# Heads' outputs of an attention block turned by transposing DMAs on the sync queue

### Which function is being tuned?

```python
x = x + attn(layernorm(x))          # x: [4, 2048, 2048]
x = x + ffn(layernorm(x))

def attn(x):
    lat = rmsnorm(x @ wkv_a_w.T, norm_w)               # 512 columns
    k, v = split(lat @ wkv_b_w.T, 2)                   # 16 heads x 128
    q = x @ wq_w.T + wq_b                              # 16 heads x 128, rope on half of q and k
    scores = einsum('bqhd,bkhd->bhqk', q, k) * scale   # causal
    o = einsum('bhqk,bkhd->bqhd', softmax(scores), v).reshape(B, S, H * DH)
    return o @ out_w.T + out_b

def ffn(x):                                            # weights rounded to fp8
    return (silu(x @ gate.T * gs) * (x @ up.T * us)) @ down.T * ds
```

### What does the change do?

The "O" jobs on TensorE and their ScalarE copies are removed. The sync engine issues one transposing DMA for each head and half in their place, from `ON[qb]` to `OT`, when VectorE has written the half; `d_heads[qb]` counts their completions. VectorE's next write to `ON[qb]`, the output projection and the load of `RES[3]` (whose place overlaps `ON`) wait for that count instead.

```diff
-        if h > 0 and s == 4:
-            put(s, ("O", h - 1, 1))
-        if s == 5:
-            put(s, ("O", h, 0))
...
+    d_heads = [sem("d_heads0"), sem("d_heads1")]
...
+        def turn_heads(h, qb):
+            e.wait_ge(v_on, 4 * h + 2 * qb + 2)
+            e.dma_start_transpose(out=A(OT, h * 1024 + qb * 512, [[16384, 128], [128, 4], [1, 128]]),
+                                  in_=ON[qb][:, :]).then_inc(d_heads[qb], 16)
+
+        for h in range(14):
+            turn_heads(h, 0)
+            turn_heads(h, 1)
+        turn_heads(14, 0)
         for t in range(8):
             if t < 2:
                 e.wait_ge(t_q, count(("Q", 15, 1)))
                 e.wait_ge(t_k, count(("K", 15, 3)))
-            elif t < 4:
+            elif t == 2:
+                turn_heads(14, 1)
+                turn_heads(15, 0)
+                turn_heads(15, 1)
                 e.wait_ge(t_av, 192)
-                e.wait_ge(t_o, 32)
+            elif t == 3:
+                for qb in range(2):
+                    e.wait_ge(d_heads[qb], 256)
...
             if bk == 0 and h > 0:
-                e.wait_ge(t_o, count(("O", h - 1, qb)))
+                e.wait_ge(d_heads[qb], 16 * h)
...
-            elif job[0] == "O":
-                _, h, qb = job
-                e.wait_ge(t_o, count(job))
-                e.activation(OT[:, h * 1024 + qb * 512:h * 1024 + qb * 512 + 512], bankb(ring(job))[:, 0:512],
-                             AFT.Identity).then_inc(s_o, 1)
...
                 if lo == 0 and d == 0:
-                    e.wait_ge(s_o, 29)
+                    e.wait_ge(d_heads[0], 240)
                 for c in range(lo, lo + n):
                     if d == 0 and c == 15:
-                        e.wait_ge(s_o, 31)
+                        e.wait_ge(d_heads[0], 256)
...
-            else:
-                _, h, qb = job
-                e.wait_ge(v_on, 4 * h + 2 * qb + 2)
-                for i in range(4):
-                    mm = e.matmul(bankb(b)[:, i * 128:(i + 1) * 128], ON[qb][:, i * 128:(i + 1) * 128], IDB,
-                                  is_transpose=True, start=(i == 0), stop=(i == 3))
...
                 if t == 4 and d == 0:
-                    e.wait_ge(s_o, 32)
+                    e.wait_ge(d_heads[1], 256)
```

More of the change, by code:

```diff
@@ L75, in first_plan @@
             (v(12), 4), (v(13), 6), (("N", 0), 7), (v(14), 4), (("X", 0), 6), (v(15), 5), (("Y", 0), 7)]
-UNITS = {"Q": 16, "K": 4, "V": 4, "N": 3, "X": 1, "Y": 1, "O": 4, "P": 16}
+UNITS = {"Q": 16, "K": 4, "V": 4, "N": 3, "X": 1, "Y": 1, "P": 16}
 KIND_COUNT = {
@@ L86 @@
     "Y": lambda h: h + 1,
-    "O": lambda h, qb: 2 * h + qb + 1,
     "P": lambda t, d: 4 * t + d + 1,
@@ L276, in build_nc @@
     s_cast = sem("s_cast")
-    s_o = sem("s_o")
     s_exp = sem("s_exp")
@@ L291, in build_nc @@
     t_v = sem("t_v")
-    t_o = sem("t_o")
     t_s = sem("t_s")
@@ L298, in build_nc @@
     t_d = sem("t_d")
-    ENDED = {"T": t_t, "Q": t_q, "K": t_k, "N": t_n, "X": t_x, "Y": t_y, "V": t_v, "O": t_o, "P": t_p}
-    EVICTED = {"T": s_t, "Q": v_q, "K": s_k, "N": v_n, "X": v_x, "Y": v_y, "V": v_v, "O": s_o, "P": v_add}
+    ENDED = {"T": t_t, "Q": t_q, "K": t_k, "N": t_n, "X": t_x, "Y": t_y, "V": t_v, "P": t_p}
+    EVICTED = {"T": s_t, "Q": v_q, "K": s_k, "N": v_n, "X": v_x, "Y": v_y, "V": v_v, "P": v_add}
     PLAN = [head_plan(h) for h in range(16)]
@@ L308, in build_nc @@
                       for job, lo, _ in st if lo == 0]
-    order += [(("P", 0, 2), 6), (("P", 0, 3), 7), (("O", 15, 1), 6)]
+    order += [(("P", 0, 2), 6), (("P", 0, 3), 7)]
     order += [(("T", 16 + t, half), 6 + half) for t in range(8) for half in range(2)]
@@ L666, in vector_prog @@
                         add(job[1], job[2])
-                    elif job[0] != "O":
+                    else:
                         evict(job)
@@ L811, in scalar_prog @@
                     evict(job)
-        evict(("O", 15, 1))
         for t in range(8):
@@ L924, in work @@
                 mm = e.matmul(bank(b, 0, 2), ONEF[0:2, 0:128], DG[0:2, 0:2], start=True, stop=True)
-            elif kind == "P":
+            else:
                 _, t, d = job
                 if lo == 0 and d == 0:
-                    e.wait_ge(s_o, 29)
+                    e.wait_ge(d_heads[0], 240)
                 for c in range(lo, lo + n):
                     if d == 0 and c == 15:
-                        e.wait_ge(s_o, 31)
+                        e.wait_ge(d_heads[0], 256)
                     if d == 0 and c % 4 == 0:
@@ L1033, in tensor_prog @@
         work(("P", 0, 3), 0, 16)
-        work(("O", 15, 1), 0, 4)
         for t in range(1, 8):
```

### What did one profiled run look like?

The page is one execution under the profiler, slowest core; times in us unless marked ns, Lnnn a source line. Parts: engine busy times, 40 slices in busy tenths (PEclk is TensorE's granted clock), DMA queues, the critical chain, the costliest instruction groups (busy, mean ns, idle before and its releaser), DMA issues.

```text
span 1669.5 us, 23252 instructions; the slowest of 8 cores (1663.9 to 1669.5 us)
## 1 busy us (share of the span) xinstructions
PE 1581.0 (95%) x8897; PEld 779.7 (47%) x9034; DVE 477.4 (29%) x1053; ACT 377.7 (23%) x508; POOL 65.9 (4%) x128
## 2 busy tenths in 40 slices
PE   3788999999998999999999999999999999999998
PEld 2544555555555544444444444444444444444444
DVE  5564455445445566111111111111111111111111
ACT  3453555555556311100000000000000000000000
POOL 0000000000000000000000000000000000000000
PEclk9899999999999999999999999999999999999999
DMA  9624325112143772535365646564444091939210
GB/s 301 173 72 77 61 51 96 20 30 33 20 68 65 114 214 89 101 31 45 33 56 47 53 37 54 49 52 38 38 39 38 1 109 55 98 79 106 79 52 29
DMA packets 33099, 117.15 MB, mean 70 GB/s; under 512 B 3744, under 2 KB 6112, under 8 KB 28128
## 3 DMA queue, kind: packets, MB, share of 16 engines
q0 software_dynamic: 17856, 58.73, 35.1%
q1 hardware_dynamic: 15136, 56.93, 10.5%
HBM read 233.08 MB, written 16.78 MB: 150 GB/s over the span
## 4 chain that ended last, share of the span: by engine, by line
PE 89%; DVE 4%; DMA 3%; issue 2%; ACT 1%; SPq 0%; DVEq 0%; ACTq 0%
PE PS L1083 20%; PE PS L1063 20%; PE PS L1069 20%; PE PS L890 7%; PE PS L1045 6%; PE PS L975 3%; PE PS L899 3%; PE PS L909 3%; PE PS L854 3%; PE PS L953 3%; DMA X<-xq 2%; PE PS L835 1%; DMA RES<-xq 1%; PE PS L934 1%; DVE ONa L600 1%
## 5 line engine op out<-in xcount | busy, mean ns | idle before, releaser
L1063 PE MATMUL PS<-X2T,W 128*128 128x512 bf16 x1506 | 344.9, 379 | 2.7 <-DVE RES L644 1.1
L1069 PE MATMUL PS<-X2T,W 128*128 128x512 bf16 x1505 | 344.9, 379 | 1.6
L696 DVE SCALAR_TENSOR_TENSOR FUSE<-PS,CF,SIL 128x512 bf16<-128x512 f32 x96 | 72.1, 751 | 589.8 <-PE PS L1069 581.3
L1063 PEld LDWEIGHTS PS<-X2T,W 128*128 128x128 fp8e4 x1536 | 150.1, 98 | 182.3 <-issue 1.5
L1069 PEld LDWEIGHTS PS<-X2T,W 128*128 128x128 fp8e4 x1536 | 150.3, 98 | 181.2
L771 ACT ACTIVATE P<-PS,NEGB 128x1024 bf16<-128x1024 f32 x192 | 172.3, 900 | 139.6 <-PE PS L953 137.0
L820 ACT ACTIVATE SIL<-PS,CF 128x512 bf16<-128x512 f32 x96 | 65.9, 687 | 584.7 <-PE PS L1063 584.7
L1083 PE MATMUL PS<-WDa,FUSE 128*128 128x512 fp8e4 x768 | 166.1, 379 | 1.2 <-DVE FUSE L696 1.2
L1083 PE MATMUL PS<-WDb,FUSE 128*128 128x512 fp8e4 x768 | 166.1, 379 | 0.0
L890 PE MATMUL PS<-XQT,WQ 128*128 128x512 bf16 x500 | 131.2, 379 | 0.9
L1083 PEld LDWEIGHTS PS<-WDa,FUSE 128*128 128x128 bf16 x768 | 75.0, 98 | 92.1 <-issue 1.7
(11 more groups left out here) (128 smaller groups left out, 1058.0 us busy)
## 6 DMA issues: line engine op xcount, KB each, us to landing
W<-gu POOLq DMA_DIRECT2D x48, 512.0 KB, 9.5
X<-xq SPq DMA_DIRECT2D x8, 1024.0 KB, 10.3
X<-xo SPq DMA_DIRECT2D x8, 1024.0 KB, 5.5
WQ<-wq POOLq DMA_DIRECT2D x16, 512.0 KB, 6.6
WO<-wo POOLq DMA_DIRECT2D x16, 512.0 KB, 10.0
RES<-xq SPq DMA_DIRECT2D x8, 1024.0 KB, 13.9
res_scr<-RES SPq DMA_DIRECT2D x8, 1024.0 KB, 5.5
RB<-res_scr SPq DMA_DIRECT2D x32, 256.0 KB, 4.4
```

The source lines that it names most:

```text
L696: e.scalar_tensor_tensor(FUSE[:, io * 1024 + qb * 512:io * 1024 + qb * 512 + 512], bank(2 * (f % 3) + 1), USC[:, io:io + 1], SIL[f % 3][:, ...
L1063: mm = e.matmul(bank(2 * (f % 3)), W8[io % 4][:, c * 128:(c + 1) * 128], X2T[:, c * 1024 + qb * 512:c * 1024 + qb * 512 + 512], start=(c = ...
L1069: mm = e.matmul(bank(2 * (f % 3) + 1), W8[io % 4][:, 2048 + c * 128:2048 + (c + 1) * 128], X2T[:, c * 1024 + qb * 512:c * 1024 + qb * 512 ...
```

### How long did it take before?

| | before |
|---|---|
| time, median of 3 runs | 1670.07 us (1669.60 to 1670.41) |
| profiled execution: time, span | 1671.04 us, 1669.5 us |
| spans of the 8 cores | 1663.9 to 1669.5 us |
| TensorE busy | 1581.0 us (95%), 8897 matmuls recorded |
| VectorE, ScalarE busy | 477.4 us (29%), 377.7 us (23%) |
| mean granted TensorE clock | 0.995 |
| heads' transposes, first and last | 175.6 and 564.0 us |

### What was expected?

The prediction took TensorE's almost gapless matmuls to set the attention stage's pace. Transposes 7 us plus ONa waits 11 less 1.5 returning gave 16.5 us of gain, all transfers hidden: 1654 us, range 1648 to 1667.

### What happened to the run time?

The edit saved 0.6% of the run time.

| | before | after |
|---|---|---|
| time, median | 1669.84 us (4 runs) | 1660.2 us (1657.86, 1659.73, 1660.69, 1661.36) |
| ratio, 95% interval | | 0.994 (0.9923 to 0.9957) |
| profiled execution: time, span | 1671.04, 1669.5 us | 1659.73, 1658.2 us |
| spans of the 8 cores | 1663.9 to 1669.5 us | 1646.9 to 1658.2 us |
| first projection matmul of head 15 | 534.0 to 539.3 us | 518.2 to 525.3 us |

What follows compares the result with a forecast made beforehand.

Steps and rivals of the forecast that it cites:

- The waits for VectorE's store: Attention stage: TensorE's 11.0 us of waits for ONa before first-half transposes go; 1 to 2 us return, mostly in last head.
- The transposes: Attention stage: removing 128 transposes from TensorE's stream, four holding it some 0.22 us, gains 32 x 0.22 = 7 us.
- All transfers hidden in 14 us or more: Transposing DMAs, 128 KB each, land before their ON buffer is rewritten: 14 us available in late heads, more in earlier ones.
- danger at head 15's transfer: Last head's first-half transfer has about 8 us; at 12 us it would stall 4 us, leaving about 12 us gain.
- The other side: Every head: transposes take some 20 us each, VectorE waits for ON, TensorE behind it; about 1715 us; slower given 0.14.

### Why was the prediction right, and where its sum was off?

The prediction was 1654 us, range 1648 to 1667, by 16.5 us of gain; measured were 1660.2 us and 9.6 us. Faster was right, and the time is in the range, in part by luck, since errors of both signs met. Two terms of the gain were too small by 3 us together, and 10 us were given back in a place that the prediction had declared hidden.

**Main cause of the outcome.** Taking the heads' transposes off TensorE shortened the 16 heads by 20 us: up to the first matmul of the output projection a core needs 360.2 us from its first scores instead of 379.8 us (core 2, its one 2.5 us wait left out). Half of that came back as stalls and a lower clock at the start of the output projection and within it, where the sync queue's transfers met weight loads on the GpSimd queue. With the two meetings taken away (head 14's first half turned by TensorE again, RES[2] loaded ahead of the last transfer) the kernel took 1650.2 us, 20 us less than before.

**The waits for VectorE's store, predicted 11.0 us less 1.5 us.** Right. With the transposes kept on TensorE and only moved between two groups of three matmuls, so that these fill the wait, the old kernel took 1660.4 us instead of 1670.1: 9.7 us.

**The transposes, predicted 7 us as 32 times 0.22 us.** Mis-sized. With 31 of the 32 halves turned by DMA and the stalls taken away the kernel took 1650.2 us, the old one with the waits filled 1660.4; 10.2 us lie between, 0.33 us for each of 31 jobs. The stretch up to the first matmul of the output projection, which has 29 of them, agrees: 370.0 us with the waits filled, 360.0 with all transposes by DMA and no stall, 0.34 us each. The 0.22 us were read at one place of the timeline; the busy time that the profile gives for them, 11.9 us, was nearer. Which part of a job costs the rest was not tried.

**All transfers hidden in 14 us or more.** This step failed, in two ways. First, the deadline: it was read from the next write to the same buffer. For head 14's first half the wait that the change puts ahead of the first matmul of the output projection (`d_heads[0]` at 240, heads 0 to 14) comes sooner, 539.27 us before the change against 543.60 us for that write, and TensorE itself waits there. The prediction looked for danger at head 15's transfer, one deadline later, where none was found: it landed in 3.4 to 4.0 us. Second, the landing: the row taken for it, 4.4 us for 256 KB, is a median of transfers at another time of the kernel. Alone a transfer did land in 2.4 us; head 14's went out 3.5 us behind four weight loads and landed after 11 to 16 us. TensorE waited 2.5 to 6.7 us, and its clock was at half for 3.4 to 10.2 us, of which 2.7 to 6.0 us lay behind the wait.

That the weight loads cause the late landing was shown by moving each suspect. With the last four weight loads held back until it had landed, the transfer took 2.7 us and no core waited for it, but those weights were then late themselves and the kernel took 1657.3 us; with the two RES loads behind it (residual rows, the next in its queue) held back instead, it still took 14.1 us. With this one half turned by TensorE the kernel took 1654.4 us, 5.8 us less than changed. The packets suggest how: while both queues had work, 272 packets of 4 KB and 287 of the transfer's 256 bytes started, as if each small one queued behind a large one. The Trainium skill, "DMA: Bandwidth & Descriptors", section "Queues, rings and completion order", says that each DMA engine goes round its queues packet by packet; the counts of the trace fit that, though it does not name the engine of a packet.

Neither the prediction nor any run looked at the wait itself. It stands ahead of the first of 16 matmuls, while head 14's output is first read by the fifteenth, at 539.25 us on core 0, 15.5 us after the transfer had landed. TensorE waited for data that it did not need yet. What the kernel takes with that wait moved to its reader was not measured.

**What stands behind a transfer.** Not in the prediction at all. The last transfer, head 15's second half, met the feed-forward weights and took 28.0 us on core 0. No matmul waited for it, as forecast, but RES[2], the next load of residual rows behind it in its queue, took 30.7 us. VectorE waited 4.3 to 9.3 us for that on every core, TensorE 0.8 to 2.3 us on the four slowest. With RES[2] ahead of the transfer, and head 14's first half on TensorE, the kernel took 1650.2 us instead of the 1654.4 with that half alone. Whether the place in the queue or the earlier issue did it stays open; in the kernel before, with no transfer ahead but a later issue beside the same weights, the load took 15.6 us.

**The other side, 1715 us by a wait in every head.** It did not come. With a head's time to land, the transfers were never waited for by VectorE on any core; their median landings were 5.3 and 2.4 us for the two halves on core 0.

The account: 1670 less 9.7 (waits) less 10.2 (transposes) plus 4.2 (RES[2]) plus 5.8 (head 14's transfer and the clock behind it) gives 1660. It must, since each term is the difference of two kernels in a row; the independent support is the stretch up to the output projection, which gives 9.9 and 10.0 us for the first two.

### What carries over to other kernels?

Before work moves from a compute engine to a DMA, list for each transfer every wait that names it, not only the one of the next writer of its buffer, and compare each wait with the first instruction that reads the data: a wait that cost nothing while the work was on the engine can cost a stall once it is a transfer. Then list which loads other queues issue shortly ahead of it. Here a transfer of many small packets landed quickly alone and several times later beside large-packet loads. Leaving that one instance on the engine gained 5.8 us; holding the loads back gained 2.9, since they were late themselves. And before a job is removed, see what it waits for: here a reordering within one step gave the same 10 us as the change did.

### What did the runs show of the hardware?

- Waits of 2 us and more often came with a lower clock of TensorE. Each of the 21 waits of 2.4 to 6.7 us in head 15's projection matmuls, in three kernels, had a half-clock stretch of 3.4 to 10.2 us, which began between 4.6 us before the end of the wait and 0.3 us behind it; so had one of 2.1 us. In the next stage it was not so regular: waits of 2.0, 2.2, 2.3 and 2.5 us had one of 3.4 us, others of 2.0, 2.3 and 2.8 us had none. No wait of 1.3 to 1.8 us had one, not even twelve in one kernel (the old transposes moved by a step), and the waits of up to 1.0 us in each head of the old kernel never had.
